# Dynamic 3x3 kernels made by three fp32 matmuls, their statistics chain spread over the rounds, and transfers of x and of the third tile issued in another order

## Chip, cores and metric

One Trainium2 chip, one of its cores, one launch. The metric is the device time of the kernel in microseconds (us); lower is better.

## What is computed

Two layers on x of 32 images, 512 channels, 48 x 48 pixels, all fp32. Each layer begins with a group norm over 32 groups of 16 channels.

```python
# layer 1, v = group_norm(x)
f   = relu(Wc @ v + bc)                          # 512 -> 128 channels, each pixel
gk1 = relu(mean(v) @ Wc.T + bc)                  # one value for each channel
g_kern = gk1 * Wkk[k] + bkk[k]                   # for the nine taps k
sk  = relu(Wc @ max_of_3x3_cells(v) + bc)        # 3x3 cells of 16x16 pixels
dynW[o, c, k] = relu(Wck[o,0]*g_kern[c,k] + Wck[o,1]*sk[c,k] + bck[o])
y   = conv3x3(f, dynW) + b_ad                    # other kernels for each image
x   = x + Wf @ y + bf                            # 128 -> 512 channels
# layer 2
x   = x + grouped_conv3x3(group_norm(x), kernels)   # 32 groups of 16 channels
```

So for each image the mean and the nine cell maxima of x give a 3x3 kernel of 128 x 128, which the image's own convolution then uses.

## The kernel before

Each engine runs one step an image, in an order written out by hand; semaphores tie the engines together. The step of image n does layer 1 of image n and layer 2 of image n - 1.

**A, channel matmuls** (a_tile). Five tiles of ten rows (480 pixels; the last 384), four chunks of 128 channels each. x is split into a high and a low half (xs), ScalarE writing the high one (x_high, line 433), VectorE the low one (x_low, line 738), and three matmuls take the place of one exact one. A ring of five xs tiles lies between. A bias matmul (line 878) opens each tile. The accumulators are two of the three banks pac. ScalarE and VectorE turn them into fh and fl (lines 439, 747).

**B, 3x3 matmuls** (b_tile), nine taps, three matmuls a tap, with dynh and dynl as the dynamic kernels; the results go to y halves (lines 445, 755). During B, VectorE takes the moments and cell maxima of the next image's x chunks 1 to 3 (lines 583, 591). x of image n + 1 lies in other slots of big than x of image n, chunk 0 excepted.

**Rounds 0 to 15.** Each round r does one pair of groups of layer 2 (d_pair, image n - 1): ScalarE normalises a group into un and hl's high half (lines 419, 423), GpSimd makes the low half (line 398), TensorE multiplies 18 times, VectorE adds the result into the tile (output, line 779). Rounds 0 to 5 also do layer 1's last matmuls (c_unit, banks pac) and residual sums (line 769), which give x1, written to memory by SyncE (write_x1, line 287). Four rounds belong to a chunk. A chunk of layer 2 lies in one of two tile slots: chunks 0 and 2 in one, 1 and 3 in the other. load_t (lines 312 to 314) reads a chunk of x1 back into a slot, and for chunks 2 and 3 first waits until the chunk before it in that slot was stored (line 309). store (line 319) waits for the chunk's four outputs.

**Between the rounds** stand the small chains. x1_means and x1_group_means (lines 677 to 697; TensorE's part line 938, behind round 6) give the means of x1; write_means sends them out. The statistics of the next image are prep_means (round 7), group_mean (line 922, behind round 8), prep_variances (round 9), group_variance (line 926, behind round 9), the root on ScalarE (line 460, behind group 22), prep_scaled (lines 630 to 642, rounds 11 and 12: reciprocal root, four scaled weights, their halves), kernel_inputs (line 933, behind round 12), then VectorE's dyn_inputs and dyn_maxima (line 657, round 13), dyn_global (line 664, round 14): nine operations each, one for each tap. Behind round 15 ScalarE makes the high half of the dynamic kernels (line 469) and VectorE the low halves of the first five xs tiles; the low half of the dynamic kernels (line 670) follows inside A of the next step. B waits for it, A doesn't.

All DMAs are issued by SyncE, in program order: a wait ahead of one holds back all behind it.

Of the kernel before, what the change touches and what calls it, by code (L numbers as in the profile page):

```python
# [5 lines left out]
F32 = mybir.dt.float32  # L6
F32R = mybir.dt.float32r
F16 = mybir.dt.float16
ALU = mybir.AluOpType
# [3 lines left out]
P = 128  # L13
# [47 lines left out]
ROOT_AFTER = 22  # L61
SECOND_ROOT_AT = 0
SPREAD_AFTER = 0
DYN_LOW_AT = 1
# [3 lines left out]
X1_SUMS_AT = 5  # L68
X1_MEANS_AT = 7
PREP_MEANS_AT = 7  # L70
PREP_VARIANCES_AT = 9
PREP_SCALED_AT = 11

# [11 lines left out]
CONSTS = 13  # L85
# [4 lines left out]
def build(nc, x, wct, bc, wkk, bkk, wck, bck, b_ad, wft, bf, kt, out):  # L90
# [7 lines left out]
    with ExitStack() as ctx:  # L98
# [21 lines left out]
        dtmp = sb("dtmp", [P, TAPS, CM])  # L120
# [5 lines left out]
        rows = sb("rows", [P, 3, CM])  # L126
# [5 lines left out]
        bcc = sb("bcc", [P, 1])  # L132
        badc = sb("badc", [P, 1])
        bfc = sb("bfc", [P, Q])
        kk9 = sb("kk9", [P, 2, TAPS])
# [4 lines left out]
        cent = sb("cent", [P, Q, TAPS + 1])  # L140
# [3 lines left out]
        ggs = sb("ggs", [P, TAPS + 1])  # L144
        gk = sb("gk", [P, TAPS])
# [10 lines left out]
        pac = [bank(f"pac{i}") for i in range(C_BANKS)]  # L156
# [19 lines left out]
        dve_dyn = sem("dve_dyn")  # L176
# [5 lines left out]
        dyn_sum = sem("dyn_sum")  # L182
# [38 lines left out]
        wcs = dtmp[:, 0:Q, :]  # L221
# [51 lines left out]
        def _(sp):  # L273
            def load_x(n, odd, c):

                if isinstance(n, int) and n == 1 and c in STATS_IN_B:
                    sp.wait_ge(max_done, Q)
                    sp.wait_ge(k_lo, K_PARTS)
                elif c in STATS_IN_B:
                    reached(sp, x1_done, (n - 2) * CUNITS + (c + 1) * OR_)  # L280
# [40 lines left out]
            def step(n, odd, d=True, more=True):  # L321
                if d:
                    if isinstance(n, int) and n == 1:
                        sp.wait_ge(k_lo, K_PARTS)
                    for c in range(2):
                        load_t(n - 1, c)
                if more:
                    for c in STATS_IN_B:
                        load_x(n + 1, 1 - odd, c)
                for c in range(2):  # L330
                    write_x1(n, c)
                    if more and c in STATS_LATE:

                        load_x(n + 1, 1 - odd, c)
# [10 lines left out]
                if d:  # L345
                    store(n - 1, 2)
                    store(n - 1, 3)
# [3 lines left out]
            for dst, src in ((wc[:, :, :], wct), (dtmp[:, 0:4, :].rearrange("p a b -> p (a b)"), wft),  # L351
                             (rows[:, 0, :], wck[0].partition_broadcast(P)), (rows[:, 1, :], wck[1].partition_broadcast(P)),
# [670 lines left out]
```

## Time and profile before

| | |
|---|---|
| median of three runs | 4095.43 us (4094.3 to 4110.99) |
| profiled execution | 4124.97 us, of it 4123.2 from the first to the last instruction |
| TensorE busy | 88% of the span |
| VectorE, ScalarE, GpSimd busy | 66%, 52%, 23% |
| mean granted TensorE clock | 0.947 |
| DMA | 667 MB, 60.2% of the sixteen engines' span |

Times in rows are microseconds from the span's start. A line number is one of the kernel before. An instruction's length overlaps the next one's on TensorE; the distance of two starts is what it costs. "Idle before" is the time for which the engine had nothing to do, with the instruction that released it.

### The profile page before, as it was taken

The page shows a single profiled execution, that of the slowest core. Times are in us where ns is not written, and L with a number is a line of the kernel's source. Part 1 is how long each engine was busy: PE and PEld are TensorE (multiplying, and loading weights), DVE is VectorE, ACT ScalarE, POOL GpSimd, SP SyncE. Part 2 cuts the span into 40 slices and gives each one's busy share as a digit, 9 for nine tenths or more (in the row PEclk, how much of TensorE's full clock was granted, in tenths as well). Part 3 has the DMA queues.
Part 4 walks back from the last instruction along what each step waited for, and adds up shares of the span by engine and source line. Part 5 has one row for each costly group of instructions (what it writes and reads, how often), then busy time and mean ns, then how long its engine had stood idle before and what let it go on. Part 6 is the DMA issues. An engine that isn't in the chain of part 4 may idle for free.

```text
span 4123.2 us, 60550 instructions
## 1 busy us (share of the span) xinstructions
PE 3635.4 (88%) x18432; PEld 2837.3 (69%) x18432; DVE 2730.7 (66%) x6196; ACT 2124.2 (52%) x3495; POOL 946.1 (23%) x1036
## 2 busy tenths in 40 slices
PE   3788998889998889998888998889988899988896
PEld 2666777667776667776666777667766677766674
DVE  6766676666676666767676766666766667676642
ACT  3355555555554555455555455555545544555554
POOL 2022222222122222122222122222222221222223
PEclk9899999999999999999999999999999999999998
DMA  4465655665655756656756656657557566566555
GB/s 102 130 172 161 183 162 154 175 167 159 186 148 146 201 150 176 169 155 157 200 150 174 170 148 164 169 158 189 155 139 197 151 175 172 145 163 181 152 139 128
DMA packets 318393, 667.00 MB, mean 162 GB/s; under 512 B 59314, under 2 KB 289076, under 8 KB 289460
## 3 DMA queue, kind: packets, MB, share of 16 engines
q1 hardware_dynamic: 318132, 663.46, 60.2%
q8 instruction: 172, 2.82, 0.3%
q14 instruction: 89, 0.73, 0.1%
HBM read 355.12 MB, written 308.28 MB: 161 GB/s over the span
## 4 chain that ended last, share of the span: by engine, by line
issue 65%; POOL 20%; PE 8%; DVE 3%; DMA 2%; ACT 1%; POOLq 1%; SPq 0%; DVEq 0%; ACTq 0%
POOL hl L398 19%; PE pb L869 1%; PE pb L871 1%; PE pb L870 1%; DMA big<-x_rows 1%; POOLq L397 1%; PE pac L869 1%; PE pd L869 1%; PE pd L871 1%; PE pd L870 1%; DVE big L779 1%; PE pac L871 0%; PE pac L870 0%; DMA out<-big 0%; DVE bst L583 0%
## 5 line engine op out<-in xcount | busy, mean ns | idle before, releaser
L398 POOL TENSOR_TENSOR hl<-un,hl 128x384 f16<-128x384 f32 x1024 | 918.7, 897 | 3098.7 <-ACT hl L423 3098.2
L419 ACT ACTIVATE un<-big,b_t,s_t 128x384 f32<-128x384 f32 x1024 | 711.1, 694 | 387.3 <-DMA big<-x_rows 379.5
L423 ACT ACTIVATE hl<-un 128x384 f16<-128x384 f32 x1024 | 539.0, 526 | 360.8 <-PE pb L871 267.7
L869 PE MATMUL pd<-hl,k_h 128*96 128x384 f16 x1536 | 540.2, 352 | 172.6 <-POOL hl L398 172.6
L869 PE MATMUL pb<-fh,dynh 128*128 128x480 f32 (+1 forms) x1440 | 551.2, 383 | 31.3 <-DVE xs L755 31.2
L779 DVE SCALAR_TENSOR_TENSOR big<-pb,kout,big 96x768 f32<-96x768 f32 x256 | 259.1, 1012 | 474.2 <-PE pb L871 474.2
L779 DVE SCALAR_TENSOR_TENSOR big<-pd,kout,big 96x768 f32<-96x768 f32 x256 | 258.8, 1011 | 460.3 <-PE pd L871 460.3
L871 PE MATMUL pb<-fh,dynl 128*128 128x480 f32 (+1 forms) x1440 | 545.9, 379 | 0.0
L870 PE MATMUL pb<-fl,dynh 128*128 128x480 f32 (+1 forms) x1440 | 544.7, 378 | 0.0
L871 PE MATMUL pd<-hl,k_l 128*96 128x384 f16 x1536 | 538.0, 350 | 0.0
L870 PE MATMUL pd<-hl,k_h 128*96 128x384 f16 x1536 | 537.6, 350 | 0.0
L869 PE MATMUL pb<-hl,k_h 128*96 128x384 f16 x1536 | 516.9, 337 | 0.0
L870 PE MATMUL pb<-hl,k_h 128*96 128x384 f16 x1536 | 513.5, 334 | 0.0
L871 PE MATMUL pb<-hl,k_l 128*96 128x384 f16 x1536 | 513.4, 334 | 0.0
L445 ACT ACTIVATE xs<-pb,badc 128x480 fp32r<-128x480 f32 (+1 forms) x160 | 103.2, 645 | 706.8 <-PE pb L871 706.8
L433 ACT ACTIVATE xs<-big,negm 128x480 fp32r<-128x480 f32 (+1 forms) x640 | 406.9, 674 | 95.8 <-PE pac L871 91.3
L583 DVE BATCH_NORM_STATS2 bst<-big 128x6 f32<-128x384 f32 x768 | 367.9, 545 | 127.9 <-DMA big<-x 127.9
L769 DVE SCALAR_TENSOR_TENSOR x1b<-pac,bfc,big 128x384 f32<-128x384 f32 x768 | 425.9, 608 | 3.8 <-DMA x_rows<-x1b 3.0
L738 DVE SCALAR_TENSOR_TENSOR xs<-big,negm,xs 128x480 fp32r<-128x480 f32 (+1 forms) x640 | 405.0, 689 | 19.2 <-ACT xs L433 18.2
L869 PEld LDWEIGHTS pd<-hl,k_h 128*96 128x96 f16 x1536 | 199.6, 130 | 272.0 <-POOL hl L398 162.1
L869 PE MATMUL pac<-xs,wch 128*128 128x480 f32 (+1 forms) x640 | 273.3, 427 | 101.4 <-DVE xs L738 101.2
L591 DVE TENSOR_REDUCE mx<-big 128x3 f32<-128x768 f32 x384 | 340.2, 941 | 0.0
(111 smaller groups left out, 5604.1 us busy)
## 6 DMA issues: line engine op xcount, KB each, us to landing
big<-x SPq DMA_DIRECT2D x128, 1152.0 KB, 19.4
x_rows<-x1b SPq DMA_DIRECT2D x128, 1152.0 KB, 5.7
big<-x_rows SPq DMA_DIRECT2D x128, 1152.0 KB, 10.6
out<-big SPq DMA_DIRECT2D x128, 1152.0 KB, 5.7
big<-x_rows SPq DMA_DIRECT2D x256, 192.0 KB, 11.5
x_rows<-mrow SPq DMA_DIRECT2D x64, 96.0 KB, 8.9
big<-kt SPq DMA_DIRECT2D x4, 288.0 KB, 11.4
big<-kt SPq DMA_DIRECT2D x2, 192.0 KB, 10.7
```

The source lines that it names most:

```text
L398: pool.tensor_tensor(hl[:, g % HL_RING, 1, :, 1:W + 1], un[:, g % U_RING], hl[:, g % HL_RING, 0, :, 1:W + 1], ALU.subtract).then_inc(hl_lo, 1)
L419: act.activation(un[:, g % U_RING], t_slot(g // GQ)[:, g % GQ], ACT.Identity, bias=b_t[:, g:g + 1], scale=s_t[:, g:g + 1]).then_inc(u_done, 1)
L423: act.activation(hl[:, g % HL_RING, 0, :, 1:W + 1], un[:, g % U_RING], ACT.Copy).then_inc(hl_hi, 1)
L433: act.activation(xs_at(0, i, nr * W), xb[:, x_slot(c, odd), r0 * W:(r0 + nr) * W], ACT.Identity, bias=negm[:, c:c + 1]).then_inc(xs_hi, 1)
L583: ins = vec.bn_stats(bst[:, c, i, :], xb[:, x_slot(c, odd), i * HALF:(i + 1) * HALF])
L591: ins = vec.tensor_reduce(mx[:, c, 3 * band:3 * band + 3], src.rearrange("p (r l w) -> p l r w", r=CELL, l=3), AX.XY, ALU.max)
L738: vec.scalar_tensor_tensor(out=xs_at(1, i, nr * W), in0=xb[:, x_slot(c, odd), r0 * W:(r0 + nr) * W], scalar=negm[:, c:c + 1], in1=f32(xs_a ...
L769: vec.scalar_tensor_tensor(out=x1b[:, c % X1_SLOTS, k, :].rearrange("p (b w) -> p b w", w=W), in0=pac[u % C_BANKS][:, 0:BW].rearrange("p ( ...
L779: vec.scalar_tensor_tensor(out=dst, in0=pair_banks(p)[0:M6, :, 0:BW], scalar=kout[0:M6, 2:3], in1=dst, op0=ALU.mult, op1=ALU.add).then_inc ...
L869: pe.matmul(acc, high_w, high_x, start=start, stop=False)
L870: pe.matmul(acc, high_w, low_x, start=False, stop=False)
L871: return pe.matmul(acc, low_w, high_x, start=False, stop=stop)
```

## The change

The nine kernels' sums leave VectorE. The host lays out a matrix wrow of 19 rows by nine taps of 128 columns: row k holds Wck[:,1] at tap k, row 9 + k holds Wck[:,0] at tap k, the last row bck. kernel_inputs now gives the nine maxima and nine copies of the mean as 18 rows (gates) of 128, the bias added by a matmul of one row. ScalarE takes their relu and then scale and bias (Wkk and bkk for the mean's rows). Three fp32 matmuls, gates by wrow, of 384 columns each, give all nine kernels in the three banks pac; from there ScalarE makes the high and VectorE the low half. As A writes to the same banks, it now waits for the low half.

The chains move: prep_means to round 6, group_mean behind round 7, prep_variances to round 8, x1_means to round 8 and x1_group_means to round 10, their matmul behind round 9. VectorE's x1_group_means waits for the root (sd_done), which ScalarE now takes behind group 24. The first five xs tiles are made behind groups 26, 28 and 30 on ScalarE and at rounds 13, 14 and 15 on VectorE.

On SyncE's queue chunk 1 of the next x is issued at the step's start, ahead of the store of chunk 3; chunks 2 and 3 between the tile loads; and the load of tile 2 ahead of the write of x1's chunk 2.

```diff
@@ constants
-ROOT_AFTER = 22
+ROOT_AFTER = 24
+GATES_AFTER = 30
-DYN_LOW_AT = 1
-X1_SUMS_AT = 5
-X1_MEANS_AT = 7
-PREP_MEANS_AT = 7
-PREP_VARIANCES_AT = 9
+PREP_MEANS_AT = 6
+PREP_VARIANCES_AT = 8
+X1_SUMS_AT = 8
+X1_MEANS_AT = 10
 PREP_SCALED_AT = 11
+GROUP_MEAN_AFTER = 7
+GROUP_VARIANCE_AFTER = 9
+KERNEL_INPUTS_AFTER = 12
+KERNELS_AFTER = 14
+X_HIGH_AFTER = {26: (0, 1), 28: (2, 3), 30: (4,)}
+X_LOW_AT = {13: (0, 1), 14: (2, 3), 15: (4,)}
+GATES = 2 * TAPS
@@ tiles
+        dyn_acc = pac[:, :, 0:3 * CM]
+        dynh_banks = dynh[:, :, :].rearrange("p (a k) m -> p a (k m)", a=C_BANKS)
@@ SyncE, step
             def step(n, odd, d=True, more=True):
+                if more:
+                    load_x(n + 1, 1 - odd, 1)
+                if not isinstance(n, int) or n >= 2:
+                    store(n - 2, Q - 1)
                 if d:
...
-                    for c in range(2):
-                        load_t(n - 1, c)
+                    load_t(n - 1, 0)
                 if more:
-                    for c in STATS_IN_B:
-                        load_x(n + 1, 1 - odd, c)
...
+                    load_x(n + 1, 1 - odd, 2)
+                if d:
+                    load_t(n - 1, 1)
+                if more:
+                    load_x(n + 1, 1 - odd, 3)
+                write_x1(n, 0)
+                if more:
+                    load_x(n + 1, 1 - odd, 0)
+                write_x1(n, 1)
                 if d:
                     store(n - 1, 0)
+                    load_t(n - 1, 2)
                 write_x1(n, 2)
-                if d:
-                    load_t(n - 1, 2)
                 write_x1(n, 3)
...
                 if d:
                     store(n - 1, 2)
-                    store(n - 1, 3)
@@ ScalarE
+            def gate_rows(n):
+                act.wait_ge(stat_mm, 3 * n + 3)
+                act.activation(gates[0:GATES, :], ps[0:GATES, 128:128 + CM], ACT.Relu).then_inc(gates_relu, 1)
+                act.wait_ge(gates_relu, n + 1)
+                act.activation(gates[0:GATES, :], gates[0:GATES, :], ACT.Identity, bias=kks[0:GATES, 1:2],
+                               scale=kks[0:GATES, 0:1]).then_inc(gates_done, 1)
...
             def dyn_high(n):
-                act.wait_ge(dyn_sum, 2 * (n + 1))
-                act.activation(dynh[:, :, :], dtmp[:, :, :], ACT.Relu).then_inc(dyn_hi, 1)
+                act.wait_ge(dyn_mm, n + 1)
+                act.activation(dynh_banks, dyn_acc, ACT.Relu).then_inc(dyn_hi, 1)
...
+                    if g == GATES_AFTER and more:
+                        gate_rows(n + 1)
+                    for i in X_HIGH_AFTER.get(g, ()) if more else ():
+                        x_high(n + 1, 1 - odd, i)
                 if more:
-                    for i in range(AHEAD):
-                        x_high(n + 1, 1 - odd, i)
                     dyn_high(n + 1)
@@ VectorE
-            def dyn_inputs(n):
-            def dyn_maxima(n, taps):
-            def dyn_global(n, taps):
...
             def dyn_low(n):
                 vec.wait_ge(dyn_hi, n + 1)
-                vec.scalar_tensor_tensor(out=dynl[:, :, :], in0=dtmp[:, :, :], scalar=0.0, in1=f32(dynh[:, :, :]),
+                vec.scalar_tensor_tensor(out=dynl[:, :, :].rearrange("p (a k) m -> p a (k m)", a=C_BANKS), in0=dyn_acc, scalar=0.0, in1=f32(dynh_banks),
                                          op0=ALU.max, op1=ALU.subtract).then_inc(dyn_done, 1)
...
-            def x1_group_means(n):
-
+            def x1_group_means(n, more):
+
+                if more:
+                    vec.wait_ge(sd_done, n + 2)
                 vec.wait_ge(stat_mm2, 2 * n + 1)
...
+                        for i in X_LOW_AT.get(r, ()):
+                            x_low(n + 1, 1 - odd, i)
                 if more:
-                    for i in range(AHEAD):
-                        x_low(n + 1, 1 - odd, i)
+                    dyn_low(n + 1)
@@ TensorE
+                acc = ps[0:GATES, 128:128 + CM]
                 for c in range(Q):
-                    ins = pe.matmul(ps[:, 16:16 + TAPS + 1], wcs[:, c, :], cent[:, c, :], start=c == 0, stop=c == Q - 1)
-                ins.then_inc(stat_mm, 1)
+                    pe.matmul(acc, cent[:, c, :], wcs[:, c, :], start=c == 0, stop=False)
+                pe.matmul(acc, f32(onesr[0:1, 0:GATES]), bcr[0:1, :], start=False, stop=True).then_inc(stat_mm, 1)
+
+            def dyn_kernels(n):
+
+                pe.wait_ge(gates_done, n + 1)
+                for i in range(C_BANKS):
+                    ins = pe.matmul(dyn_acc[:, i, :], gates[0:GATES + 1, :], wrow[0:GATES + 1, i * 3 * CM:(i + 1) * 3 * CM],
+                                    start=True, stop=True)
+                ins.then_inc(dyn_mm, 1)
...
                 pe.wait_ge(wc_done, n + 1)
-                reached(pe, x1_done, n * CUNITS)
+                pe.wait_ge(dyn_done, n + 1)
                 for t in range(NT):
                     a_tile(n, t)
-                pe.wait_ge(dyn_done, n + 1)
```

## Rows read from the trace of the kernel before

**Rows 1.** The page: busy time of TensorE.

```profile
PE 3635.4 (88%) x18432; PEld 2837.3 (69%) x18432; DVE 2730.7 (66%) x6196; ACT 2124.2 (52%) x3495; POOL 946.1 (23%) x1036
```

**Rows 2.** Waits, whole span: who waited for whom; us in total, times, longest.

```profile
PE pd L869 <- POOL hl L398: 172.6, 74, 18.0
...
PE pac L869 <- DVE xs L738: 101.2, 61, 5.5
...
PE pb L869 <- DVE xs L755: 31.2, 13, 23.7
```

**Rows 3.** TensorE in order of time: start, length, line, tile, idle before.

```profile
282.54 0.51 PE L878 MATMUL pac<-onesr,bmat 128*128 128x480 f32 x1
...
1908.27 0.76 PE L869 MATMUL pac<-xs,wch 128*128 128x480 f32 x1 [2.73 <-DVE xs L738]
...
1924.34 0.39 PE L869 MATMUL pb<-fh,dynh 128*128 128x480 f32 x1
...
1930.43 0.33 PE L943 MATMUL ps<-spread,ones 128*128 128x64 f32 x2
...
1930.56 0.47 PE L869 MATMUL pb<-fh,dynh 128*128 128x480 f32 x1
...
1990.24 0.39 PE L938 MATMUL ps<-nmean,ind 128*128 128x4 f32 x2 [0.73 <-DVE nmean L679]
...
1997.32 0.55 PE L869 MATMUL pd<-hl,k_h 128*96 128x384 f16 x1 [3.69 <-POOL hl L398]
...
2014.10 0.36 PE L869 MATMUL pd<-hl,k_h 128*96 128x384 f16 x1 [0.26 <-POOL hl L398]
...
2018.11 1.05 PE L933 MATMUL ps<-cent,dtmp 128*128 128x10 f32 x8 [0.84 <-DVE dtmp L636]
...
2031.03 0.65 PE L869 MATMUL pac<-xs,wch 128*128 128x480 f32 x1 [2.72 <-DVE xs L738]
...
3911.25 0.52 PE L878 MATMUL pac<-onesr,bmat 128*128 128x480 f32 x1
```

**Rows 4.** Stretches: length, busy time of each engine, granted clock, DMA share, GB/s.

```profile
1997.30:2000.70 3.40, 3.11 (x9) 1.62 (x9) 1.26 (x7) 3.34 (x6) 0.73 (x1) 0.53 0.57 224
...
1263.80:1286.70 22.90, 18.38 (x103) 13.05 (x101) 16.17 (x39) 13.17 (x22) 7.14 (x9) 0.93 0.17 53
```

**Rows 5.** ScalarE in order of time, around the third and fourth tile.

```profile
1995.04 0.71 ACT L419 ACTIVATE un<-big,b_t,s_t 128x384 f32<-128x384 f32 x1 [9.30 <-DMA big<-x_rows]
...
2007.91 0.26 ACT L460 ACTIVATE va<-ps,eps 128x4 f32<-128x4 f32 x1 [2.25 <-PE ps L926]
...
2011.82 0.71 ACT L419 ACTIVATE un<-big,b_t,s_t 128x384 f32<-128x384 f32 x1 [2.49 <-DMA big<-x_rows]
...
2012.98 0.69 ACT L419 ACTIVATE un<-big,b_t,s_t 128x384 f32<-128x384 f32 x1
```

**Rows 6.** SyncE's queue in order of time: stores and tile loads.

```profile
1981.54 0.63 SPq L312 DMA_DIRECT2D big<-x_rows  x1
...
1994.85 0.34 SPq L319 DMA_DIRECT2D out<-big  x1
...
2000.53 0.62 SPq L312 DMA_DIRECT2D big<-x_rows  x1
```

**Rows 7.** VectorE in order of time: means, scaling chain, output 15, x tiles.

```profile
1994.60 0.34 DVE L686 TENSOR_SCALAR mrow<-ps 128x192 f32<-128x192 f32 x1
...
2014.81 0.15 DVE L630 TENSOR_SCALAR va<-ps 128x4 f32<-128x4 f32 x1
...
2016.40 1.57 DVE L636 TENSOR_SCALAR dtmp<-wc,va 128x128 f32<-128x128 f32 x4
...
2029.35 1.00 DVE L779 SCALAR_TENSOR_TENSOR big<-pb,kout,big 96x768 f32<-96x768 f32 x1
...
2030.27 3.85 DVE L738 SCALAR_TENSOR_TENSOR xs<-big,negm,xs 128x480 fp32r<-128x480 f32 x6
...
2036.78 1.35 DVE L670 SCALAR_TENSOR_TENSOR dynl<-dtmp,dynh 128x1152 fp32r<-128x1152 f32 x1
```

More of the change, by code:

```diff
@@ L125, in build @@
         wfl = sb("wfl", [P, C], F32R)
-        rows = sb("rows", [P, 3, CM])
+        gates = sb("gates", [P, CM])
+        wrow = sb("dyn_rows", [P, TAPS * CM])
+        bcr = sb("bcr", [P, CM])
         ind = sb("ind", [P, GC, GQ])
@@ L154, in build @@
         b_t = sb("b_t", [P, G])
-        pac = [bank(f"pac{i}") for i in range(C_BANKS)]
+        pac = ctx.enter_context(nc.psum_tensor("pac", [P, C_BANKS, 512], F32))
         pb = ctx.enter_context(nc.psum_tensor("pb", [P, 2, 512], F32))
@@ L181, in build @@
         cent_done = sem("cent_done")
-        dyn_sum = sem("dyn_sum")
+        gates_relu = sem("gates_relu")
+        gates_done = sem("gates_done")
+        dyn_mm = sem("dyn_mm")
         dyn_hi = sem("dyn_hi")
@@ L366, in _ @@
             images(sp, step)
+            store(N - 2, Q - 1)
             for c in range(2):
@@ L822, in step @@
                             prep_variances(n + 1)
+                    if r == X1_SUMS_AT:
+                        x1_means(n)
+                    if r == X1_MEANS_AT:
+                        x1_group_means(n, more)
+                    if more:
                         if r == PREP_SCALED_AT:
@@ L827, in step @@
                             prep_scaled(n + 1, 2)
-                        if r == PREP_SCALED_AT + 2:
-                            dyn_inputs(n + 1)
-                            for part in DYN_HALVES:
-                                dyn_maxima(n + 1, part)
-                        if r == PREP_SCALED_AT + 3:
-                            for part in DYN_HALVES:
-                                dyn_global(n + 1, part)
+                        for i in X_LOW_AT.get(r, ()):
+                            x_low(n + 1, 1 - odd, i)
                 if more:
-                    for i in range(AHEAD):
-                        x_low(n + 1, 1 - odd, i)
+                    dyn_low(n + 1)
             memsets()
@@ L849, in _ @@
                 prep_scaled(0, i)
-            dyn_inputs(0)
-            for part in DYN_HALVES:
-                dyn_maxima(0, part)
-            for part in DYN_HALVES:
-                dyn_global(0, part)
             for i in range(AHEAD):
                 x_low(0, 0, i)
+            dyn_low(0)
             images(vec, step)
@@ L995 @@
     from concourse.bass_utils import run_bass_kernel_spmd
+    kks = np.zeros((GATES, 2), np.float32)
+    kks[0:TAPS, 0] = 1.0
+    kks[TAPS:, 0] = np.asarray(L0_conv_Wkk)
+    kks[TAPS:, 1] = np.asarray(L0_conv_bkk)
+    wck = np.asarray(L0_conv_Wck)
+    wrow = np.zeros((GATES + 1, TAPS, CM), np.float32)
+    for k in range(TAPS):
+        wrow[k, k] = wck[:, 1]
+        wrow[TAPS + k, k] = wck[:, 0]
+    wrow[GATES] = np.asarray(L0_conv_bck)
     laid_out = {
```

103 lines of the change are left out of this document (37 added, 66 removed).

## The prediction

> **What bounds the kernel now.** I read the busy times first: TensorE is busy 88% of the span [rows 1]. That figure doesn't say what it loses, so I read the waits next: by name it waits for GpSimd's halves of the second layer's input 172.6 us, and for the first x halves of VectorE 101.2 us [rows 2]. Then I followed one image on TensorE's timeline [rows 3]. I call F the first x matmul of layer 1; F to the next F is one image. Over 29 images the bias matmuls that open each lie 3911.25 - 282.54 = 3628.7 us apart [rows 3], so an image costs 125.1 us, and the kernel is a sum of 32 such images; 1 us an image is some 30 us of the whole.
>
> The image from F = 1908.27 to 2031.03 takes 122.8 us [rows 3]. It divides at four marks. Layer 1's channel matmuls run from F to 1924.34 (16.1 us). The 3x3 matmuls and rounds 0 to 7 follow without a large hole. Round 8 starts at 1997.32 after 3.69 us of waiting: it needs the third tile, for which ScalarE had been idle 9.30 us until 1995.04 [rows 5]. Round 12 starts at 2014.10 after 0.26 us: it needs the fourth tile, for which ScalarE was idle 2.49 us until 2011.82 [rows 5]. I call that moment T. From T to the next F are 19.2 us.
>
> The small wait at round 12 is the one to read. SyncE issues the store of chunk 1 at 1994.85, right behind round 7's output, and the load of the fourth tile only at 2000.53, when that store has landed, since both use the same buffer [rows 6]. The load lands at T, 11.3 us later. So T stands 17.0 us behind round 7's store, whatever TensorE does in between. Four rounds need about 12 us at the full clock. Round 8's wait of 3.69 us, its slow clock afterwards (0.53 granted over 3.4 us [rows 4]) and the statistics' small waits all lie inside those 17 us.
>
> So three pieces count: F to round 7's output, the fixed store and load to T, and T to the next F. The last isn't always 19.2 us. In another image it is 1263.8 to 1286.7, 22.9 us at a mean clock of 0.93 [rows 4]. The middle of these two is 21.0, and I take that as the mean of before.
>
> **The third tile sooner, and why it is worth nothing.** Its load, issued at 1981.54 [rows 6], goes ahead of chunk 2's write of x1, but must still wait for chunk 0's store. It can go a microsecond or so sooner, and without that write ahead of it in the queue it may land 1 to 3 us sooner, so round 8 starts up to 3 us sooner. TensorE then stands longer ahead of round 12 instead, because T doesn't depend on it. I count 0. What it does change is where TensorE is idle: about 5 to 6 us ahead of round 12, in place of 3.7 ahead of round 8.
>
> **F to round 7's output.** (a) VectorE's low part of the dynamic kernels, 1.35 us [rows 7], leaves layer 1, and the five x tiles are ready when it starts. Of the 101.2 us that TensorE waits for x halves [rows 2], the holes ahead of F, 2.73 us each [rows 3], make 31 x 2.73 = 84.6; the other 16.6 us lie inside layer 1, 0.54 an image, and each such stop also costs a slower restart. I take -0.9 (15.2 us instead of 16.1), bounds -1.6 and 0. That the clock is slow for a while behind the hole stays as it is. (b) x chunk 1 is now issued behind round 11, long before the busy stretch, so waits of TensorE for VectorE's y halves end: 31.2 us in all [rows 2], of which all but 23.7 in the first image is spread over the others: -0.3. (c) The group means' matmul leaves the place behind round 6, where TensorE waited 0.73 us for it and spent 0.39 on its two instructions ahead of round 7 [rows 3]: -1.1, bounds -1.1 and -0.7. Chunk 1's store goes sooner by as much, and T with it.
>
> **Round 7's output to T.** Store and load stay. The small writes of the means were issued right behind the load and now go after T, since VectorE is held up (below). That may take up to 0.8 us off; worse order with chunk 3's write could add 0.6. I take -0.3.
>
> **T to the next F.** Here the change adds a wait: the x1 means on VectorE, at round 10, wait for the first root, which ScalarE now does behind group 24, the first of the fourth tile. So VectorE stands from round 10 to T + 1.16 (the group's two activations, 2011.82 to 2012.98 [rows 5]) + 0.26 (the root [rows 5]) = T + 1.4. Queued behind it on VectorE are output 11 and the scaling chain; TensorE's round 13 needs that output, and the gate matmuls need the chain. The means' six small operations take 0.34 for the first [rows 7] and about 0.2 for each other, as short links of the root's chain do: 1.2 (before, with a stop for ScalarE in it, it was longer); output 11 takes 0.92 (2029.35 to 2030.27 [rows 7]); the root's chain 1.59 (2014.81 to 2016.40), the four scalings 1.57 [rows 7]. Sum T + 6.7, so the gate matmuls start about T + 6.8. Before they started at 2018.11 - 2011.82 = T + 6.3 [rows 3]: +0.5.
>
> The gate matmuls become ten instructions of 128 columns instead of eight of 10 columns that took 1.05 [rows 3]: +0.2. The three fp32 matmuls of 384 columns stand new on TensorE between rounds 14 and 15. The nearest row is the fp32 spread matmul of 64 columns: two instructions, and the next matmul starts 0.13 us after the first, 1930.56 against 1930.43 [rows 3]. By columns, 0.13 x 3 x 384 / 64 = 2.3 us; a part of the 0.13 is fixed, so 2.0, which I take; twice that at half the clock. The lower bound is the x matmul of 480 columns, whose three kinds fill F to 1924.34 with 64 in 16.1 us, so at most 0.25 each and 0.75 for the three. (By the Trainium skill, FP8 and Floating Point Precision, TensorE Precision Notes, true fp32 takes four passes through the array; the pair's time agrees.) ScalarE's gate rows, two activations of some 0.3 us, are done when these start.
>
> The tail: before, VectorE did output 15 and then x tile 0, and TensorE stood 2.72 us besides the bias matmul of 0.51 that it did in that time, 3.2 together [rows 3]. Now layer 1 writes over the banks that hold the kernels, so it waits for output 15 (0.3 for round 15's last matmul to end, 0.92), x tile 4 (3.85 / 6 = 0.64 [rows 7]) and the low part (1.3), and the bias matmul comes behind (0.2 to 0.5): 3.6 against 3.2, +0.4. VectorE also loses the eighteen operations for the nine taps. In part they made output 15 late, so the old tail holds some of their cost already; the rest of it TensorE never waited for.
>
> So 19.2 + 0.5 + 0.2 + 2.0 + 0.4 = 22.3. The slow stretch that follows the long wait now falls on round 12. At half clock for 3.4 us it costs 1.7, but round 12 ends at T + 2.3 + 3.0 + 1.7 = T + 7.0, about when the gate matmuls could start: 0.2. I add 0.3 for images with a second slow stretch: 22.8, or +1.8 against 21.0. Bounds: 20.5 (if VectorE isn't the last there and fp32 is cheap) and 25.
>
> **Sum for an image.** -0.9 - 0.3 - 1.1 - 0.3 + 1.8 = -0.8 us; times 30, -24 us on a profiled execution of 4125. Prologue and last image have the same work on their paths within 3 us. The median of the runs shown is 4095.43, 0.7% below the profiled one: -24 gives 4071. A measurement of this kernel tells 0.5% (20 us) from no change, hardly less.
>
> **Rivals.**
> Slower, by the clock: round 12's wait is now the longest of the image, and what follows it isn't covered by a load any more. If the slow stretch lasts twice as long or comes back after the wait at the gate matmuls, as in the image of 22.9 us, rounds 12 to 15 and the fp32 matmuls lose another 2.1 us in each image: -0.8 + 2.1 = +1.3, 39 us, 4134. It decides when TensorE's idle stretch ahead of round 12 exceeds that ahead of round 8 before, which I expect; against it, a stretch of uninterrupted rounds follows, where before there was another wait inside the slow one. (The Trainium skill, TensorE: Matmul & The Clock Gate, HAM oscillation, warns of this pattern: short matmul bursts parted by DMA waits restart at half clock every time.)
> Faster: the transfers are less crowded and TensorE and VectorE no longer meet in layer 1: 17.0 to T becomes 16, layer 1 takes 14.8: together another -1.0 at least, so 4040.
> Nothing: VectorE's eighteen operations and the third tile were hidden, the new fp32 matmuls and the wait take exactly what round 7 and layer 1 give (T to F 23.6): 4095.
>
> **How the numbers follow.** Chances: the forecast, 4050 to 4084, 0.40; faster rival 0.22; nothing, 4085 to 4110, 0.20; slower rival 0.18. Point 4071. The range takes most of both outer cases and the bounds of T to F: 4015 to 4132. Below 4075 lie the faster rival and a bit over half of the forecast, 0.45; within 0.5%, 0.35; above 4116, 0.20.
>
> **What the new profile would show.** Round 8's wait under 1.5 us and round 12's at 4 us or more: the third tile was worth nothing by itself. Round 7's output to T still 16.5 to 17.5 us. VectorE idle at the x1 means until ScalarE's root. The fp32 matmuls in six instructions of 0.32 us spacing, and F 22 to 23.5 us behind T. I am wrong if T moves more than 2 us, if layer 1 stays at 16 us, or if round 12 and 13 run slow for more than 3.5 us.

## The result, and the profile after

The changed kernel is slower: median 4140.47 us of six runs (4128.88 to 4144.0) against 4100.93 us of six runs of the kernel before (4094.3 to 4110.99). The ratio is 1.0091, 95% interval 1.0072 to 1.011. Its profiled execution took 4137.59 us, 4135.8 from the first to the last instruction. 4071 was forecast, and the range ended at 4132.

The page of the changed kernel, busy times and the clock in 40 slices:

```profile
PE 3670.0 (89%) x18688; PEld 2884.0 (70%) x18688; DVE 2569.5 (62%) x5557; ACT 2126.7 (51%) x3559; POOL 960.6 (23%) x1036
...
PEclk9899999999999999999999999999999999999997
```

VectorE lost 161 us of work (2730.7 before [rows 1]), as the change means it to. TensorE gained 35 us.

The waits over the whole span (waiting engine and line, who released it: us in total, times, longest). L858 is the matmuls' line now, L867 the bias matmul, L668 the low half of the dynamic kernels, L686 the means' first operation, L470 the root:

```profile
PE pd L858 <- POOL hl L408: 234.9, 95, 18.0
...
DVE mrow L686 <- ACT va L470: 151.2, 31, 6.2
...
PE pac L867 <- DVE dynl L668: 98.1, 32, 3.1
...
PE pb L858 <- DVE xs L755: 23.8, 1, 23.8
```

Against [rows 2]: the y wait is down to the first image's. The wait for the first x halves has turned into one for the low half of the kernels, 98.1 for 101.2 us. The wait for GpSimd's halves has grown from 172.6 to 234.9.

TensorE in order of time, in an image whose layer 1 opens at 1919.37 (start, length, line, tile, idle before), to hold against [rows 3]:

```profile
1919.37 0.66 PE L867 MATMUL pac<-onesr,bmat 128*128 128x480 f32 x1 [3.09 <-DVE dynl L668]
...
2004.01 0.36 PE L858 MATMUL pd<-hl,k_h 128*96 128x384 f16 x1 [1.37 <-POOL hl L408]
...
2024.39 0.36 PE L858 MATMUL pd<-hl,k_h 128*96 128x384 f16 x1 [3.72 <-POOL hl L408]
...
2029.13 1.05 PE L923 MATMUL ps<-wcs,cent 128*18 128x128 f32 x8
...
2044.88 0.45 PE L867 MATMUL pac<-onesr,bmat 128*128 128x480 f32 x1 [3.09 <-DVE dynl L668]
```

Round 8 waits 1.37 us instead of 3.69, round 12 waits 3.72 instead of 0.26. And the hole ahead of layer 1 is still there, 3.09 us, with another name.

SyncE's queue in the same image (compare [rows 6]), and ScalarE at the fourth tile (compare [rows 5]):

```profile
2003.74 0.34 SPq L327 DMA_DIRECT2D out<-big  x1
2010.76 0.62 SPq L320 DMA_DIRECT2D big<-x_rows  x1
```

```profile
2022.10 0.71 ACT L429 ACTIVATE un<-big,b_t,s_t 128x384 f32<-128x384 f32 x1 [7.57 <-DMA big<-x_rows]
```

VectorE around the root and at the end of the image (compare [rows 7]):

```profile
2023.74 0.36 DVE L686 TENSOR_SCALAR mrow<-ps 128x192 f32<-128x192 f32 x1 [4.99 <-ACT va L470]
...
2027.23 0.88 DVE L657 TENSOR_SCALAR wcs<-wc,va 128x128 f32<-128x128 f32 x4
2029.24 1.01 DVE L779 SCALAR_TENSOR_TENSOR big<-pd,kout,big 96x768 f32<-96x768 f32 x1 [1.14 <-PE pd L860]
...
2041.83 1.01 DVE L779 SCALAR_TENSOR_TENSOR big<-pb,kout,big 96x768 f32<-96x768 f32 x1 [2.96 <-PE pb L860]
2042.76 0.70 DVE L738 SCALAR_TENSOR_TENSOR xs<-big,negm,xs 128x480 fp32r<-128x480 f32 x1
2043.39 1.35 DVE L668 SCALAR_TENSOR_TENSOR dynl<-pac,dynh 128x1152 fp32r<-128x1152 f32 x1
```

The last three lines are the new hole: VectorE stands 2.96 us while TensorE does round 15, and then does three things in a row, only the last two of which layer 1 needs.

Two stretches (length, busy times, granted clock, DMA share, GB/s): from T to the next layer 1, and the slow stretch in it.

```profile
2022.10:2045.50 23.40, 18.02 (x91) 11.91 (x92) 13.78 (x28) 13.95 (x25) 7.86 (x8) 0.93 0.45 135
2025.30:2028.70 3.40, 3.40 (x12) 2.14 (x11) 2.63 (x10) 3.37 (x6) 1.71 (x3) 0.50 0.94 238
```

The same marks as in the prediction, averaged over images 2 to 29 of each trace (differences of starts; "round 7" is the end of its output, T the start of group 24's first activation, F the first x matmul), for the two kernels and all experiments:

| us an image | F to B | B | rounds 0 to 7 | round 7 to T | T to F | image | ratio to before |
|---|---|---|---|---|---|---|---|
| before, first profile | 16.05 | 29.90 | 40.70 | 17.45 | 21.00 | 125.10 | |
| before, second profile (e4) | 16.01 | 30.02 | 40.69 | 17.44 | 20.17 | 124.33 | |
| changed | 14.86 | 29.47 | 39.54 | 18.23 | 23.59 | 125.69 | 1.0091 |
| e1, low half first | 13.33 | 29.47 | 39.54 | 18.35 | 20.01 | 120.69 | 0.9716 |
| e2, root behind group 22 | 14.85 | 29.47 | 39.54 | 18.27 | 23.86 | 125.99 | 1.0081 |
| e3, fp32 matmuls twice | 14.55 | 29.47 | 39.54 | 18.05 | 27.35 | 128.96 | 1.0389 |
| e5, before + queue order | 16.00 | 29.46 | 40.70 | 17.25 | 19.83 | 123.24 | 0.9892 |
| e6, tile 2 back | 14.37 | 29.47 | 39.55 | 19.42 | 22.36 | 125.18 | 1.0063 |
| e7 = e1 + filler | 13.32 | 29.47 | 39.55 | 18.33 | 18.84 | 119.52 | 0.9632 |
| e9 = e7 + square, root | 13.33 | 29.47 | 39.54 | 18.07 | 18.66 | 119.07 | 0.9610 |
| e10 = e1 + 19-row filler | 13.33 | 29.47 | 39.55 | 18.19 | 20.40 | 120.94 | 0.9713 |
| e11 = e1 + fp32 filler | 13.33 | 29.47 | 39.54 | 18.21 | 18.86 | 119.41 | 0.9621 |
| e12 = e5 + x tiles early | 16.11 | 29.46 | 40.69 | 17.26 | 19.36 | 122.89 | 0.9872 |
| e13 = e12 + filler | 16.17 | 29.46 | 40.70 | 17.78 | 18.43 | 122.55 | 0.9830 |

Against the second profile of before, the change gives back 1.15 + 0.55 + 1.15 us in the first three columns, and loses 0.8 and 3.4 in the last two: +1.36 an image, 38 us over these 28 images. The prologue adds: F of the first image stands at 50.3 us instead of 47.4. The last two images and the end give back 4.5 us, so that the two spans lie 37.7 us apart (4135.8 and 4098.1). The measured difference of the medians is 39.5.

### The profile page after: what moved, and what is told of

Read it like the earlier page. It is cut to its first block, busy times and chain, and to the rows that moved or that the text cites. A ratio compares the mean times of both kernels' runs of the same rounds, so it can differ in the third digit from the quotient of the medians.

```text
span 4135.8 us, 60434 instructions
## 1 busy us (share of the span) xinstructions
PE 3670.0 (89%) x18688; PEld 2884.0 (70%) x18688; DVE 2569.5 (62%) x5557; ACT 2126.7 (51%) x3559; POOL 960.6 (23%) x1036
## 4 chain that ended last, share of the span: by engine, by line
issue 65%; POOL 20%; PE 9%; DVE 2%; DMA 2%; ACT 1%; POOLq 1%; SPq 0%; DVEq 0%; ACTq 0%
POOL hl L408 19%; PE pb L858 1%; PE pb L860 1%; PE pb L859 1%; DMA big<-x_rows 1%; PE pac L858 1%; POOLq L407 1%; PE pd L858 1%; PE pd L859 1%; PE pd L860 1%; PE pac L859 1%; PE pac L860 1%; DMA out<-big 1%; DVE big L779 1%; DVE x1b L769 0%
## 5 line engine op out<-in xcount | busy, mean ns | idle before, releaser
L408 POOL TENSOR_TENSOR hl<-un,hl 128x384 f16<-128x384 f32 x1024 | 933.2, 911 | 3094.2 <-ACT hl L433 3094.0
L858 PE MATMUL pd<-hl,k_h 128*96 128x384 f16 x1536 | 541.1, 352 | 234.9 <-POOL hl L408 234.9
L858 PE MATMUL pb<-fh,dynh 128*128 128x480 f32 (+1 forms) x1440 | 549.6, 382 | 23.8 <-DVE xs L755 23.8
L858 PE MATMUL pb<-hl,k_h 128*96 128x384 f16 x1536 | 510.3, 332 | 0.0
L859 PE MATMUL pb<-hl,k_h 128*96 128x384 f16 x1536 | 507.7, 331 | 0.0
L738 DVE SCALAR_TENSOR_TENSOR xs<-big,negm,xs 128x480 fp32r<-128x480 f32 (+1 forms) x640 | 414.5, 694 | 101.8 <-ACT xs L443 100.9
L858 PEld LDWEIGHTS pd<-hl,k_h 128*96 128x96 f16 x1536 | 200.3, 130 | 326.3 <-POOL hl L408 223.4
L858 PE MATMUL pac<-xs,wfh 128*128 128x384 f32 x768 | 306.1, 399 | 17.2 <-DVE x1b L769 5.9
```

The costliest lines, as they stand in the source:

```text
L408: pool.tensor_tensor(hl[:, g % HL_RING, 1, :, 1:W + 1], un[:, g % U_RING], hl[:, g % HL_RING, 0, :, 1:W + 1], ALU.subtract).then_inc(hl_lo, 1)
L738: vec.scalar_tensor_tensor(out=xs_at(1, i, nr * W), in0=xb[:, x_slot(c, odd), r0 * W:(r0 + nr) * W], scalar=negm[:, c:c + 1], in1=f32(xs_a ...
L858: pe.matmul(acc, high_w, high_x, start=start, stop=False)
L859: pe.matmul(acc, high_w, low_x, start=False, stop=False)
```

## The experiments

**e4. How far the first profile stands for a usual run.** The kernel before, unchanged.

> The kernel before, unchanged, for a second profile. The prediction scaled from one profiled execution of 4125 us whose images took 125.1 us in the mean, while its median run was 4095. Theory (that execution had more slow-clock images than a usual one): a second profile shows about 124.3 us an image, the difference lying between the fourth tile's landing and layer 1, 20.2 instead of 21.0 us, and total about 4100. Rival (profiling itself adds the 25 us): the second profile shows 125.1 again.

It took 4099.98 us, with images of 124.33 us, and the difference lies between T and F, 20.17 for 21.00. The theory holds: the profiled execution on which the prediction's sum stood had more slow clock behind T than a usual one (slow time between round 6 and F: 7.8 us an image, against 6.4), and profiling doesn't add 25 us. It is one execution; the kernel before, timed again beside each group of experiments, had medians of 4101 to 4112 us.

**e2. Is VectorE's wait for the root the cause?**

```diff
-ROOT_AFTER = 24
+ROOT_AFTER = 22
```

> The changed kernel with the first root on ScalarE behind group 22 again instead of 24, so that VectorE's x1 means no longer stand until the fourth tile has landed (4.9 us an image). Theory (TensorE doesn't feel that wait, because round 12 at the slow clock ends later than VectorE's chain): 0 to 0.4 us an image, 4128 to 4142 us, and the wait at the means gone. Rival (the wait is the cause of the loss: it holds the gate matmuls and round 13): 1 to 1.5 us an image, 4095 to 4110 us.

Ratio 1.0081 (1.0053 to 1.0109), 4146.49 us: no change. The wait of 4.9 us an image isn't felt in this kernel; e9 shows that it is felt where round 12 isn't slow. The gate matmuls start 7.8 us behind T here, 7.5 in the changed kernel; in the image shown above they start at 2029.13, two microseconds after VectorE's scalings began (2027.23, 0.88 long). They waited for TensorE's own round 12, of whose 4.7 us 3.4 ran at half clock (2024.39 to 2029.13, and the slow stretch in it).

**e3. The price of the fp32 matmuls.**

```diff
             def dyn_kernels(n):
...
-                for i in range(C_BANKS):
+                for i in range(2 * C_BANKS):
+                    i = i % C_BANKS
```

> The changed kernel with the three fp32 matmuls issued twice, the second time over the first, with the same result. It prices them. Theory (they stand alone on the path between rounds 14 and 15): 1.9 to 2.1 us an image more, 60 to 66 us, about 4203 us. Rival (part of them lies beside a wait of round 15 for its input, so they cost less than their length): under 1 us an image, below 4172 us.

Ratio 1.0389 (1.0343 to 1.0435), and T to F grew by 3.76 us, not 2. The three take 2.13 us in the changed kernel, from the first to round 15's first matmul; six instructions, the first two 0.43 us apart and the others 0.32. The second three cost 1.93 where the clock stays full. The rest of the 3.76 is clock. TensorE in order of time, and two stretches of that image:

```profile
2094.35 5.56 PE L931 MATMUL pac<-dyn_rows,gates 19*128 19x384 f32 x12
2099.84 0.56 PE L858 MATMUL pb<-hl,k_h 128*96 128x384 f16 x1
```

```profile
2086.70:2096.90 10.20, 10.20 (x56) 6.74 (x55) 6.79 (x9) 6.23 (x12) 4.57 (x5) 1.00 0.47 167
2096.90:2103.70 6.80, 6.80 (x17) 3.45 (x17) 0.00 (x0) 1.13 (x1) 0.00 (x0) 0.50 0.01 2
```

TensorE is busy without a stop in both, 10.20 of 10.20 and 6.80 of 6.80 us, and the clock halves in the middle of the fp32 matmuls. Neither theory had that. e10 and e11 take it up.

**e1. The order behind round 15.** x tile 4 and the low half come ahead of output 15.

```diff
                 for r in range(PAIRS):
+                    if r == PAIRS - 1 and more:
+                        x_low(n + 1, 1 - odd, 4)
+                        dyn_low(n + 1)
                     if d:
                         output(n - 1, r)
...
-                if more:
-                    dyn_low(n + 1)
```

> The changed kernel with one order turned round on VectorE: x tile 4 and the low half of the dynamic kernels come ahead of output 15, not behind it. Theory (the new chain behind round 15 is what costs): output 15, x tile 4 and the low half stand in series between round 15 and layer 1, 3.4 us of TensorE idle an image, and the slow clock behind it costs 1.7 more. VectorE has time for both while TensorE does round 15, so 4.5 to 5 us an image go, 135 to 150 us: about 3990 to 4005 us, ratio to before 0.973 to 0.977. Rival (that time is only handed on: layer 1 then waits for VectorE's x halves, or the transfers set the image's length): under 1 us an image goes, 4110 to 4140 us, and holes appear inside layer 1 or ahead of round 8.

3992.6 us, ratio 0.9716 (0.9688 to 0.9744), 5.0 us an image, the upper end of what the theory had; the ratio is a tenth of a percent below its range. VectorE, in order of time:

```profile
1971.95 1.01 DVE L779 SCALAR_TENSOR_TENSOR big<-pd,kout,big 96x768 f32<-96x768 f32 x1 [0.70 <-PE pd L861]
1972.89 1.96 DVE L738 SCALAR_TENSOR_TENSOR xs<-big,negm,xs 128x480 fp32r<-128x480 f32 x3
1975.24 1.36 DVE L668 SCALAR_TENSOR_TENSOR dynl<-pac,dynh 128x1152 fp32r<-128x1152 f32 x1 [0.39 <-ACT dynh L486]
1977.17 1.01 DVE L779 SCALAR_TENSOR_TENSOR big<-pb,kout,big 96x768 f32<-96x768 f32 x1 [0.58 <-PE pb L861]
```

Layer 1 opens at 1976.84 straight behind round 15, before output 15 is even done; the stretch 1977 to 1990 has TensorE busy for 13.00 of 13.00 us at a clock of 1.00:

```profile
1977.00:1990.00 13.00, 13.00 (x64) 11.49 (x64) 12.24 (x20) 10.91 (x19) 0.00 (x0) 1.00 0.87 208
```

So the hole was worth 3.4 us by itself and 1.5 more by the clock of the layer behind it (14.86 to 13.33; the slow time in it falls from 3.3 us an image to none).

**e5 and e6. The order of SyncE's queue.** e5 puts the new order of SyncE's step into the kernel before, nothing else. With it, as in the changed kernel (its diff above doesn't show it), load_x no longer waits for x1_done before it reads x chunks 1 to 3. e6 takes the third tile's load of the changed kernel back behind the write.

```diff
# e6
                     store(n - 1, 0)
-                    load_t(n - 1, 2)
                 write_x1(n, 2)
+                if d:
+                    load_t(n - 1, 2)
                 write_x1(n, 3)
```

> The kernel before with the new order of SyncE's queue alone (x chunks sooner, third tile ahead of chunk 2's write). Theory (the third tile's wait is only moved to the fourth, whose load hangs on chunk 1's store, and that store now stands behind x1's writes, which start later): the third tile lands 3 us sooner, TensorE's wait ahead of round 12 grows by as much, the fourth tile lands at the same time or up to 0.7 us later; the y waits of 0.3 us an image go. Ratio to before 0.995 to 1.005. Rival (the third tile's wait was real time): 3 us an image less, ratio 0.978 to 0.985.

> The changed kernel with the third tile's load behind the write of x1's chunk 2 again; the x loads keep their new places. Theory (chunk 1's store, issued 1.2 us sooner than before, gets only 0.3 us of that back because x1's writes of chunks 2 and 3 are now ahead of it in the DMA rings): the fourth tile's load goes 0.5 to 0.9 us sooner behind chunk 0's last output, TensorE's wait moves back ahead of round 8, the kernel takes 0.3 to 0.9 us an image less, 10 to 27 us: ratio to before about 1.002 to 1.006 instead of 1.009. Rival (the order of these two is all the same to the fourth tile): ratio 1.008 to 1.010.

e5: ratio 0.9892 (0.9861 to 0.9924), better than expected by half a percent. The third tile lands 3.6 us sooner in the mean; TensorE's stop ahead of round 8 falls from 3.8 to 0.2 us, the one ahead of round 12 rises from 0.4 to 3.4 (against the second profile of before), and T stands where it stood (58.1 us behind round 0 before, 57.95 now). That part of the theory holds. Its round 12, in order of time:

```profile
1990.44 0.55 PE L871 MATMUL pd<-hl,k_h 128*96 128x384 f16 x1 [3.89 <-POOL hl L400]
```

The 1.1 us an image that it does gain are 0.56 in B (x sooner), 0.2 ahead of T and 0.34 behind it: the gate matmuls start 7.0 us behind T in both orders, so the slow round 12 costs nothing against before, where VectorE held them up to the same moment.

e6: ratio 1.0063 (1.0041 to 1.0086), 0.5 us an image less, inside the theory's 0.3 to 0.9 (its ratio, 1.002 to 1.006, is just missed), but not for its reason. The fourth tile's load doesn't go sooner; it goes 8.1 us behind its store instead of 6.9, and round 7 to T is 19.4 us, 1.2 more. Behind T this is won back: the stop is ahead of round 8 again, round 12 runs at the full clock (slow time from T to F 0.1 us an image instead of 5.1), and T to F takes 22.4 instead of 23.6. The half microsecond that is left is layer 1's, 14.86 to 14.37, where the slow time falls from 3.3 to 2.3 us.

What both show together with the kernel before: chunk 1's store is issued 40.9, 40.9, 39.7 and 39.7 us behind round 0 (before, e5, changed, e6), and the fourth tile's load, which goes when the store is done, 46.8, 46.7, 46.6 and 47.8. Issuing the store 1.15 us sooner did not bring the load 1.15 us sooner in either order. What the store waits for can be read off the last write of x1. That is issued at 33.5 us in all four, and lands at 43.7, 43.0, 43.7 and 44.9. In the changed kernel and in e6 the load goes 2.9 us behind this landing, image by image (correlation 0.98 and 0.99 over 28 images each), whenever the store was issued. In e5, where the write lands 2.1 us behind the store's issue, the store takes 5.8 us and no longer follows it. Why the write lands 1.2 us later in e6 than in the kernel before, with the same order of writes and tile loads around it, stays open.

**e7 and e9. The clock behind the fourth tile.** Fourteen matmuls that nobody reads, inside TensorE's wait, on e1.

```diff
                     if r == GROUP_VARIANCE_AFTER:
                         x1_group_means(n)
+                    if r == 11 and d:
+                        pe.wait_ge(x1_done, (n + 1) * CUNITS)
+                        for _ in range(14):
+                            pe.matmul(pac[:, 0, 0:MAXW], wfh[:, 0:P], wfh[:, 0:MAXW], start=True, stop=True)
```

> The kernel with the low half ahead of output 15, and 14 idle matmuls of 480 columns (3.0 us at the full clock, nobody reads their result) behind round 11, inside TensorE's wait for the fourth tile. Only the clock can gain by them. Theory (the slow clock behind that wait, 3.4 to 6.8 us, is a part of the loss between the landing and layer 1): rounds 12 and 13 run at the full clock, the gate matmuls start about 1.7 us sooner, 20.0 us from the landing to layer 1 become 17.5 to 18.5; 1.5 to 2.5 us an image, 45 to 75 us: 3920 to 3950 us, ratio 0.955 to 0.961. Rival (VectorE's chain behind the root sets that part, whatever the clock): the gate matmuls wait for VectorE and under 0.5 us an image goes, ratio 0.968 to 0.973.

> The same with 20 idle matmuls, the square of chunk 3 behind group 15 instead of 16 (ScalarE does it while it waits for the third tile) and the first root behind group 22. Theory (these take away a stop of 2.2 us inside round 8 and the hold of VectorE; with the full clock kept, VectorE's chain behind the root would be the next thing late, and the earlier root removes it): another 0.5 to 1.5 us an image below the run with the filler alone, ratio 0.945 to 0.957. Rival (only the fourth tile's landing and the slow clock count): no difference from the run with the filler alone, within 0.2%.

e7: 3954.33 us, ratio 0.9632 (0.9602 to 0.9662). T to F falls by 1.17 us; 1.5 to 2.5 had been expected. The gate matmuls start at T + 6.1 instead of 7.3, and now they do wait for VectorE's scalings, 0.7 us an image. In one whole image the clock never leaves 1.00:

```profile
1900.00:2019.50 119.50, 113.01 (x601) 90.03 (x600) 80.68 (x174) 65.77 (x112) 28.84 (x32) 1.00 0.64 175
```

e9: 3946.4 us, ratio 0.961 (0.9574 to 0.9647), not to be told from e7, and 0.45 us an image less by the traces, against an expected 0.5 to 1.5. By the number the rival, that only T and the clock count, fits better; the trace shows the theory's mechanism. TensorE's wait for the scalings, e7 and then e9 (the 7.8 us that are left stand ahead of the second image):

```profile
PE ps L924 <- DVE wcs L657: 27.1, 31, 4.5
```

```profile
PE ps L924 <- DVE wcs L657: 7.8, 2, 4.5
```

In 18 of 28 images the clock stays full behind T, and T to F is 18.09 us, 0.75 less than in e7. In the other 10 it is 19.69: the idle matmuls start sooner in e9 (4.4 us ahead of T, in e7 1.9) and are over at about T; TensorE then stands for 2.4 us (1.9 in the other 18), and round 12 runs slow again. One of these ten:

```profile
1930.52 4.64 PE L969 MATMUL pac<-wfh 128*128 128x480 f32 x20
...
1937.53 0.55 PE L859 MATMUL pd<-hl,k_h 128*96 128x384 f16 x1 [2.38 <-POOL hl L408]
```

So VectorE's wait for the root is worth 0.7 us an image once round 12 is fast, and e2 could not show it because the slow round 12 covered it. A filler placed later in the wait, with the earlier root, was not tried.

**e10 and e11. Which work keeps the clock.** As e7, but five fp32 matmuls of 384 columns: e10 with 19 rows (wrow with itself), e11 with all 128 (wfh with ones).

> The kernel with the low half ahead of output 15, and in TensorE's wait for the fourth tile five idle fp32 matmuls of the new kind (19 rows by 128, 384 columns, 0.64 us each at the full clock, 3.2 us in all). Theory (work on 19 of 128 rows doesn't keep the clock up, which is why the doubled fp32 matmuls cost 3.8 us an image instead of 2.1 and were followed by slow stretches with TensorE never idle): rounds 12 and on are slow as without them, or slower, 20.0 to 22 us from the landing to layer 1, ratio to before 0.971 to 0.985. Rival (any uninterrupted work keeps the clock): as with the 14 idle matmuls on 128 rows, 18.8 us, ratio 0.961 to 0.965.

> The same with five idle fp32 matmuls on all 128 rows. It parts the number of rows from the data type. Theory (the rows count): the full clock is kept, 18.8 us from the landing to layer 1, ratio 0.961 to 0.966. Rival (fp32 in four passes is what lets the clock fall): as with 19 rows.

e10: ratio 0.9713 (0.9697 to 0.9729), e1's. e11: 0.9621 (0.9605 to 0.9637), e7's. The clock is slow behind T in 27 of 28 images of e10 and 26 of e1, and in none of e7 and e11. So it isn't the data type. What remains is the number of rows or the data: wrow is mostly zeros, as it is in the real fp32 matmuls, while wfh isn't. These two runs don't part them, and it was not tried further. e10, in order of time, and the two stretches across the change of clock; then e11, the filler and the rounds behind it:

```profile
1959.00 4.27 PE L969 MATMUL pac<-dyn_rows 19*128 19x384 f32 x10
1963.19 0.56 PE L859 MATMUL pd<-hl,k_h 128*96 128x384 f16 x1
```

```profile
1958.50:1961.50 3.00, 3.00 (x12) 1.71 (x11) 0.33 (x2) 1.93 (x4) 0.63 (x1) 1.00 0.01 3
1961.60:1968.40 6.80, 6.80 (x20) 3.64 (x19) 3.67 (x15) 6.50 (x12) 3.73 (x5) 0.50 0.78 209
```

```profile
1933.50:1937.20 3.70, 3.70 (x15) 2.35 (x14) 0.00 (x0) 0.54 (x1) 0.00 (x0) 1.00 0.29 34
1938.90:1945.70 6.80, 6.08 (x38) 4.19 (x39) 6.27 (x17) 6.67 (x13) 3.83 (x4) 1.00 0.81 217
```

```profile
1938.94 0.36 PE L859 MATMUL pd<-hl,k_h 128*96 128x384 f16 x1 [1.25 <-POOL hl L408]
```

In e10 TensorE isn't idle for a moment ahead of the fall, and round 12 (from 1963.19) runs at half clock with 0.53 us matmuls. In e11 TensorE even stops for 1.25 us ahead of round 12, and the clock stays.

**e12 and e13. Are the fp32 matmuls needed?** e5 with the five x tiles made early, as the change does, and their low halves ahead of output 15; the tap sums stay on VectorE. e13 adds the filler.

```diff
+X_HIGH_AFTER = {26: (0, 1), 28: (2, 3), 30: (4,)}
...
                 for r in range(PAIRS):
+                    if r == PAIRS - 1 and more:
+                        for i in range(AHEAD):
+                            x_low(n + 1, 1 - odd, i)
                     if d:
                         output(n - 1, r)
```

> The kernel before, without the fp32 matmuls: the new queue order, and the first five x tiles made early (high halves behind groups 26, 28, 30; low halves ahead of output 15). The sums for the nine taps stay on VectorE. Theory (the fp32 matmuls are 2.1 us an image on the path, and what they make possible, layer 1 without a hole, doesn't need them): 124.3 us an image less 1.1 (queue), 3.0 (hole) and 1.5 to 2 (clock in layer 1): 118 to 119 us, ratio 0.952 to 0.962. Rival (VectorE needs the relief: its eighteen tap sums and five x tiles together make layer 1 or round 15 wait): over 120.5 us an image, ratio above 0.97, and TensorE waits for x halves or output 13.

> The same with the 14 idle matmuls on 128 rows behind round 11. Theory (the gate matmuls of this kernel wait for VectorE's chain behind output 11 rather than for TensorE, so only a part of the slow stretch is felt): 0.3 to 1.2 us an image less than without them, ratio 0.943 to 0.958. Rival (the slow stretch is fully hidden behind VectorE here): the same as without, within 0.2%.

e12: 4055.17 us, ratio 0.9872 (0.9855 to 0.9888), against 0.9892 for e5: next to nothing. The theory fell, its rival holds. VectorE, in order of time:

```profile
1996.77 2.44 DVE L660 SCALAR_TENSOR_TENSOR dtmp<-rows,ggs 128x128 f32<-128x128 f32 x9
1999.13 1.00 DVE L782 SCALAR_TENSOR_TENSOR big<-pd,kout,big 96x768 f32<-96x768 f32 x1
2000.06 2.44 DVE L667 SCALAR_TENSOR_TENSOR dtmp<-rows,gk,dtmp 128x128 f32<-128x128 f32 x9
2002.42 3.23 DVE L741 SCALAR_TENSOR_TENSOR xs<-big,negm,xs 128x480 fp32r<-128x480 f32 x5
2005.56 1.01 DVE L782 SCALAR_TENSOR_TENSOR big<-pb,kout,big 96x768 f32<-96x768 f32 x1
```

VectorE runs without a stop here, with 4.9 us of tap sums, and comes to the first x half at 2002.42, 1.6 us after round 15 ended on TensorE (its last matmul starts at 2000.6). Layer 1 stays at 16.1 us. This settles that order only: in this kernel layer 1 doesn't wait for the tap sums, and x halves ahead of the last nine of them were not tried. e13: ratio 0.983 (0.9814 to 0.9847), 0.4% less than e12, 0.34 us an image, at the theory's lower edge; its ratio lies outside, since that stood on e12's. T to F falls by 0.93 us, the gate matmuls start at T + 5.5 instead of 7.0, but T comes 0.5 us later. So here too it was the slow round 12 that held them, and not VectorE as the theory said.

## Why the prediction was wrong

Three steps failed: round 7's output to T, where a store issued sooner was to be done sooner (1.1 us an image of the miss of 2.2), the base of 21.0 us for T to the next F (0.8), and the sum from T to the next F (0.8).

**The steps that held.** Layer 1: -0.9 forecast, -1.2 measured. B: -0.3 forecast, -0.5. Round 7's end: -1.1 forecast, -1.15. The third tile sooner, worth nothing by itself: the stops are 1.2 and 4.1 us ahead of rounds 8 and 12 in the changed kernel, 3.8 and 0.4 before. The fp32 matmuls: 2.0 forecast, 2.13. The tail: 3.6 forecast, 3.60. VectorE's wait for the root is there, 4.9 us.

**Round 7's output to T, -0.3 forecast, +0.8 measured.** The prediction said of the group means' matmul: "Chunk 1's store goes sooner by as much, and T with it." The store did, 39.7 instead of 40.9 us behind round 0; T moved by only 0.35 (57.8 against 58.1), since the load behind it left at 46.6 instead of 46.8. I had taken the 5.7 us of one store for its own length. In the traces the store is done 2.9 us behind the landing of x1's last write (e5 and e6 above), and that landing didn't move, so a sooner issue only waits longer; no run moves the write by itself. e6 shows that the order of load and write alone doesn't mend it. This step carried 1.1 us, the largest share of the miss.

**T to the next F, +1.8 forecast on 21.0, 22.8; measured 23.6.** The terms in TensorE's order, against before's second profile: the gate matmuls start 0.5 us later (7.48 against 6.95 behind T), take 0.4 longer from their start to round 13 (1.30 against 0.91; 0.2 forecast), the fp32 matmuls 2.1 in most images, the tail 0.5. Their sum is 3.5, the measured difference 3.4. Against the 22.8 that were forecast, the 0.8 too much are small shares of each: the gate matmuls 0.2, their length 0.2, fp32 matmuls, round 14 and tail 0.1 each.

The reason given for the start of the gate matmuls was the wrong one: the prediction put it down to VectorE, "VectorE stands from round 10 to T + 1.16", with its scalings done at T + 6.7, and priced the slow round 12 at 0.2. The chain up to the scalings came as summed (they begin at 2027.23, T + 5.1), but they took 0.88 us and not 1.57, so VectorE is through at about T + 6.1, where the gate matmuls start in e7. It is the slow round 12 that holds them: until T + 7.0, the forecast's own figure, where the slow stretch is 3.4 us long, and until as much as T + 8.2 where it is 6.8, as in 14 of 28 images. e2 took VectorE's wait away and changed nothing. e7 kept the clock, and the gate matmuls came 1.2 us sooner. That rounds 12 and 13 run slow for more than 3.5 us was one of the prediction's own signs of being wrong, and for round 12 it came in half the images. Two things that the new profile was to show came otherwise: round 7's output to T is 18.2 us, not 16.5 to 17.5, and F stands 23.6 us behind T, not 22 to 23.5.

**The slower rival.** It had the place right, and its "idle stretch ahead of round 12 exceeds that ahead of round 8 before" came about (4.1 against 3.8). Its price it had wrong: rounds 13 to 15 and the fp32 matmuls ran at the full clock in all 28 images, only round 12 lost, 1.2 us an image (e7) of the rival's 2.1. That its 4134 lies nearest to the measured 4140 is in part luck. Nor has the clock become worse over the whole: its mean is 0.953 in the changed kernel and 0.952 in the second profile of before. Slow time from round 8 to T falls from 5.1 to 1.6 us an image, and from T to F it rises from 0.9 to 5.1: the slow stretch behind the third tile has moved behind the fourth, where nothing covers it.

**The base, 21.0.** The prediction called the middle of two images the mean, from a single execution 0.6% slower than the median of the runs, and then took the difference off the median. A run at the median has 20.2 there (e4). The two kernels differ by 0.59 us an image in their first profiles, and by 1.36 with the second one of before; the medians show the latter. This is 0.8 us of the miss.

Together, 1.1 (T) + 0.8 (T to F) + 0.8 (base) - 0.3 (layer 1) - 0.2 (B) = 2.2 us an image; forecast -0.8, measured +1.36.

**What the prediction didn't ask.** It summed output 15, x tile 4 and the low half into the tail and called it +0.4. That tail and the slow clock behind it are 5.0 us an image, nearly four times the loss, and a matter of three statements' order (e1). VectorE had 2.96 us to spare right there.

**Which part of the change does what.** Taken apart: the queue order is worth -1.1% by itself (e5); early x tiles without relief of VectorE next to nothing in the one order tried (e12, -0.2%); the fp32 matmuls cost 2.1 us and free 4.9 us of VectorE, which pays only when layer 1 can start at once: with the order of e1 the whole is 2.8% faster than before, without it 0.9% slower. The best measured are e7, e11 and e9, 3.7 to 3.9% below before.

## What to carry to other kernels

When work moves from an engine to the matmul engine to relieve the first, list what the matmul engine still waits for at that place: here it went on waiting for the relieved engine, for three operations in an order that nobody had revised, and the relief came to nothing until one of them stepped back. A stop that is moved along the matmul engine's order kept its length here and took its slow clock with it; ask which work covers that clock at the new place. A wait that costs nothing while something slower runs beside it (VectorE's, in e2) can be the next to cost when that is mended (e7), so test it again then. And before a sum is made from one profiled execution, its own time should be held against the median: if it is off, so is the stage in which the executions differ, and it belongs into the bounds.

## What the runs showed of the hardware

The granted clock fell to half (from 2.4 to 1.2 GHz) while TensorE was busy without a stop, with fp32 matmuls of 19 rows with mostly zeros in them. In e10 the clock went from 1.00 to 0.50 at 1961.57, inside ten such instructions, with 3.00 of 3.00 us busy ahead of it; the same number with 128 full rows in e11 kept 1.00, and so did fourteen fp32r matmuls in e7. Three matmuls of 19 rows in a row (2.1 us) stayed at the full clock in all images of the changed kernel between 2 and 29. Six (4.1 us at the full clock, e3) were followed or broken by a slow stretch in 19 of 28 images, with 1.2 us of slow time in the mean up to round 15 and 1.9 in the 3 us behind. The busy share of the profile doesn't tell the three kinds apart. The Trainium skill (TensorE: Matmul & The Clock Gate, What's actually happening) says that the gate is set by how busy the engine has been. e10's rows don't agree if "busy" is the profile's busy time, 3.00 of 3.00 us there. Whether the rows or the zeros matter stays open.
